# Gathers without a memset between them, and extra bfloat16 products in the edge sums of a graph network kernel

## The diff under test

The memset and the wait for it behind each gather and each late scatter are gone, as are the waits for landings two back in the sort and in the early gathers; the two scatter semaphores become one. TensorE waits for the one-hot matrix, the copied weights, ScalarE's half and VectorE's half at every group. In the narrow stages it also makes, after each product, a product of a bfloat16 identity with 500 broadcast bfloat16 columns into a PSUM bank that nothing reads, and 16 of these before the first group; the wide stage and the one beside the scan make none.

```diff
--- before.py
+++ after.py
@@ -1752,22 +1752,18 @@
     def __init__(self, G, s, later):
         self.G, self.now = G, FE - later
         self.rows, self.place = s.sb("edge_rows", [128, F, 4], I32), s.sb("edge_place", [128, F], I32)
-        self.scattered, self.fetched = [s.sem(f"scattered{j}") for j in range(2)], s.sem("fetched")
-        self.rest, self.rested = s.sb("rest", [128, 256]), s.sem("rested")
+        self.scattered, self.fetched = s.sem("scattered"), s.sem("fetched")
 
     def send(self, pool, f):
         pool.indirect_dma_start(self.G.sorted[:, :], bass.IndirectOffsetOnAxis(ap=self.place[:, f:f + 1], axis=0),
-                                self.rows[:, f, :], None).then_inc(self.scattered[f % 2], 16)
+                                self.rows[:, f, :], None).then_inc(self.scattered, 16)
 
     def gpsimd(self, pool):
         for f in range(self.now, FE):
             self.send(pool, f)
-            pool.memset(self.rest[:, :], 0.0).then_inc(self.rested, 1)
-            pool.wait_ge(self.rested, f - self.now + 1)
 
     def sync(self, sp):
-        for j in range(2):
-            sp.wait_ge(self.scattered[j], 16 * len(range(j, FE, 2)))
+        sp.wait_ge(self.scattered, 16 * FE)
         sp.dma_start(self.G.edges[:, :, :], self.G.sorted[0:ET * 128, :].rearrange("(p j) w -> p j w", p=128)).then_inc(self.fetched, 16)
         sp.wait_ge(self.fetched, 16)
 
@@ -1872,8 +1868,6 @@
                 for f in range(scatter.now):
                     if f % FB == 0:
                         pool.wait_ge(placed, f // FB + 1)
-                    if f >= 2:
-                        pool.wait_ge(scatter.scattered[f % 2], 16 * (f // 2))
                     scatter.send(pool, f)
 
             @block.tensor
@@ -2229,8 +2223,6 @@
                     pool.dma_start(dT[:, g, :, :], fill[at:at + TT * 128, :].rearrange("(t q) h -> t q h", t=TT)).then_inc(dload, 16)
                 if sums:
                     for g in range(sums.slots):
-                        if g >= 2:
-                            sums.landed(pool, g - 2)
                         sums.gather(pool, g)
 
             @block.sync
@@ -2431,12 +2423,12 @@
 class EdgeSums:
 
 
-    def __init__(self, G, s, table, W, H, TW, acc, slots, room=None, bank=0, banks=None, split=None):
+    def __init__(self, G, s, table, W, H, TW, acc, slots, room=None, bank=0, banks=None, split=None, clock=True):
         self.G, self.table, self.W, self.H, self.TW, self.acc, self.slots = G, table, W, H, TW, acc, slots
         self.HT = TW.shape[2] if H else 0
         self.WH = W + self.HT
         self.wide = self.WH > 512
-        self.bank = bank
+        self.bank, self.clock = bank, clock and not self.wide
         self.banks = banks or (3 if self.wide else 5)
         self.C = W // H if H else W
         self.split = split or (0 if H <= 1 else H // 2)
@@ -2446,7 +2438,6 @@
             self.R = room[:, 0:slots * self.WH].rearrange("p (u w) -> p u w", u=slots)
         self.hot = [s.sb(f"hot{j}", [128, TB, P]) for j in range(HB)]
         self.got = [s.sem(f"got{j}") for j in range(slots)]
-        self.rest, self.rested = s.sb("rest", [128, 32]), s.sem("rested")
         self.summed, self.put, self.hot_done, self.tails, self.low, self.high = [s.sem("edge_" + x) for x in (
             "summed", "put", "hot", "tails", "low", "high")]
 
@@ -2456,8 +2447,6 @@
             pool.wait_ge(self.summed, g - self.slots + 1)
         pool.indirect_dma_start(self.R[:, u, 0:self.W], None, self.table[:, :],
                                 bass.IndirectOffsetOnAxis(ap=self.G.edges[:, g, 0:1], axis=0)).then_inc(self.got[u], 16)
-        pool.memset(self.rest[:, :], 0.0).then_inc(self.rested, 1)
-        pool.wait_ge(self.rested, g + 1)
 
     def landed(self, eng, g):
         eng.wait_ge(self.got[g % self.slots], 16 * (g // self.slots + 1))
@@ -2513,12 +2502,14 @@
     def tensor(self, pe, g):
         u, k, half, b = g % self.slots, g % self.banks, self.WH // 2, g // TB
         hot = self.hot[b % HB][:, g % TB, :]
-        if g % TB == 0:
-            pe.wait_ge(self.low if self.split else self.tails if self.H else self.hot_done, b + 1)
+        pe.wait_ge(self.hot_done, b + 1)
+        if self.H:
+            pe.wait_ge(self.tails, b + 1)
+            pe.wait_ge(self.high, g + 1)
+        if self.split:
+            pe.wait_ge(self.low, b + 1)
         if not self.H:
             self.landed(pe, g)
-        elif g % 2 == 0:
-            pe.wait_ge(self.high, g + 2)
         if g >= self.banks:
             pe.wait_ge(self.put, g - self.banks + 1)
         if self.wide:
@@ -2527,6 +2518,13 @@
         else:
             mm = pe.matmul(self.G.PS[0:P, self.bank + k, 0:self.WH], hot, self.R[:, u, :], start=True, stop=True)
         mm.then_inc(self.summed, 1)
+        if self.clock:
+            keep_clock(pe, self.G)
+
+
+def keep_clock(pe, G):
+
+    pe.matmul(G.PS[:, 6, 0:4 * P], G.ident_b[:, :], G.iota_b[:, :].unsqueeze(1).to_broadcast([128, 4, P]), start=True, stop=True)
 
 
 def aggregate(nc, G, sums, early=0, own=None, ranking=None):
@@ -2581,6 +2579,8 @@
             def _(pe):
                 if ranking:
                     ranking.tensor(pe)
+                for _ in range(0 if sums.wide else 16):
+                    keep_clock(pe, G)
                 for g in range(ET):
                     sums.tensor(pe, g)
 
@@ -3206,7 +3206,7 @@
         edge_weights(nc, G, AL, H, TW, False, True, None)
 
         def beside(stage):
-            return EdgeSums(G, stage, table, W, H, TW, acc, 20, room, bank=6, banks=2, split=1)
+            return EdgeSums(G, stage, table, W, H, TW, acc, 20, room, bank=6, banks=2, split=1, clock=False)
         with Stage(nc) as s2:
 
             xc, z = s2.sb("xc", [128, KD, NC]), s2.sb("z", [128, KD, NC])
```

## The computation

```python
def _segment_sum(src, seg, n):
    return jax.ops.segment_sum(src, seg, n)

# block 3 (blocks 1 and 2 have attention of the same kind; block 0 has no attention weights)
proj = (x @ gat_w.T).reshape(n, NH, FOUT)
e = jax.nn.leaky_relu(s_src[src] + s_tgt[tgt], 0.2)
exp_e = jnp.exp(e - jnp.max(e))
denom = jax.ops.segment_sum(exp_e, tgt, num_segments=n)
attn = exp_e / (denom[tgt] + 1e-16)
agg = jax.ops.segment_sum(proj[src] * attn[:, :, None], tgt, num_segments=n)
```

## The kernel as it stood

| | us |
|---|---|
| median of 3 executions | 10343.22 |
| lowest, highest | 10330.69, 10353.55 |
| the profiled execution | 10353.55 |
| its span in the profile | 10351.8 |

### One profiled run, no edit

The page is one execution under the profiler, slowest core; times in us unless marked ns, Lnnn a source line. Parts: engine busy times, 40 slices in busy tenths (PEclk is TensorE's granted clock), DMA queues, the critical chain, the costliest instruction groups (busy, mean ns, idle before and its releaser), DMA issues. The chain is left out here.

```text
span 10351.8 us, 94405 instructions
## 1 busy us (share of the span) xinstructions
PE 6476.0 (63%) x25974; PEld 4022.6 (39%) x25974; DVE 5081.0 (49%) x10547; ACT 2679.4 (26%) x6047; POOL 4106.1 (40%) x6219
## 2 busy tenths in 40 slices
PE   6848455798477545468965544654854677537756
PEld 6724233344454423247743223322442333213334
DVE  7832365322777544531147554445563888543121
ACT  0112000222344223212224331331232555212211
POOL 2625477001288357420044764770121555110111
PEclk5569666899698756679976665666876899768868
DMA  4200233010366333214423324330030222210012
GB/s 107 62 5 10 68 91 87 29 37 31 105 173 169 84 110 91 57 33 165 164 69 101 90 71 119 92 89 4 15 105 27 64 68 68 69 48 8 7 62 78
DMA packets 440723, 758.81 MB, mean 73 GB/s; under 512 B 172573, under 2 KB 268795, under 8 KB 437521
## 3 DMA queue, kind: packets, MB, share of 16 engines
q0 software_dynamic: 182080, 437.26, 15.6%
q1 hardware_dynamic: 239987, 295.32, 9.0%
q10 hardware_dynamic: 18136, 20.19, 0.6%
HBM read 669.59 MB, written 82.56 MB: 73 GB/s over the span
## 5 line engine op out<-in xcount | busy, mean ns | idle before, releaser
L2457 POOL DMA_INDIRECT R<-table,edges x1248 | 1288.1, 1032 | 638.5 <-POOL rest L2459 190.1
L2511 DVE TENSOR_TENSOR acc<-acc,PS 125x256 f32 (+3 forms) x1664 | 704.8, 424 | 1193.6 <-PE PS L2528 621.0
L2528 PE MATMUL PS<-R,hot 128*125 128x256 f32 (+1 forms) x1664 | 687.7, 549 | 484.3 <-issue 248.1
L2528 PEld LDWEIGHTS PS<-R,hot 128*125 128x125 f32 x1664 | 373.2, 257 | 798.0 <-issue 616.6
L2471 ACT ACTIVATE R<-R,TW 128x128 f32<-128x128 f32 (+1 forms) x1248 | 493.9, 431 | 709.3 <-DMA R<-table,edges 691.1
L2276 PE MATMUL PS<-S,hotT 125*128 125x100 bf16 (+1 forms) x6240 | 364.8, 219 | 476.5 <-DVE hotT L2383 409.3
L2526 PE MATMUL PS<-R,hot 128*125 128x258 f32 x1664 | 463.0, 436 | 192.0 <-DVE acc L2509 170.2
L2457 POOL DMA_INDIRECT xx<-table,edges x416 | 426.1, 1024 | 310.7 <-PE PS L2528 239.8
L1759 POOL DMA_INDIRECT sorted_edges<-edge_rows,edge_place x391 | 402.4, 1029 | 327.3 <-DVE edge_place L1997 113.5
L2457 POOL DMA_INDIRECT room<-table,edges x416 | 418.1, 1005 | 262.7 <-PE PS L2528 110.8
L2276 PEld LDWEIGHTS PS<-S,hotT 125*128 125x128 bf16 x6240 | 316.6, 113 | 525.5 <-DVE hotT L2383 376.0
(11 more groups left out here) (719 smaller groups left out, 13634.4 us busy)
## 6 DMA issues: line engine op xcount, KB each, us to landing
rowb<-slo_row SPq DMA_DIRECT2D x260, 250.0 KB
W<-in_L_ffn_W1p SPq DMA_DIRECT2D x32, 1024.0 KB
W<-in_L_ffn_W2p SPq DMA_DIRECT2D x32, 1024.0 KB
near<-dst_row SPq DMA_DIRECT2D x98, 256.0 KB
R<-table,edges POOLq DMA_INDIRECT x1248
W<-in_L_ffn_w SPq DMA_DIRECT2D x16, 1024.0 KB
hib<-hi_mask SPq DMA_DIRECT2D x260, 50.0 KB
g<-gate_rows POOLq DMA_DIRECT2D x8, 1568.0 KB
```

The lines of the kernel that those rows point to most:

```text
L2457: pool.indirect_dma_start(self.R[:, u, 0:self.W], None, self.table[:, :], bass.IndirectOffsetOnAxis(ap=self.G.edges[:, g, 0:1], axis=0)).t ...
L2511: v.tensor_tensor(to, to, self.G.PS[0:P, self.bank + k, 0:self.WH], ALU.add).then_inc(self.put, 1)
L2528: mm = pe.matmul(self.G.PS[0:P, self.bank + k, 0:self.WH], hot, self.R[:, u, :], start=True, stop=True)
```

## Expected

GpSimd was taken to set the pace. Narrow stages -170 us, wide stage -30, stage beside the scan 0, sort -50 and later scatters -20 gave 10343 - 270 = 10073 us; predicted 10070 us, range 9930 to 10250.

## Timing with the edit

New time over old: 1.033, so slower.

| | before | after |
|---|---|---|
| median of 3 executions, us | 10343.22 | 10682.89 |
| lowest, highest, us | 10330.69, 10353.55 | 10681.89, 10693.84 |
| span in the profile, us | 10351.8 | 10685.8 |

The changed kernel is slower: ratio 1.033, 95% interval 1.0311 to 1.0349, some 340 us. First the lines of the page after the change: busy time of the engines, then groups of instructions (busy us, mean ns of one | idle us of the engine before them, and who ended it).

A forecast was written before the change was run, and what follows sets the result against it.

The forecast's parts named there:

- the finer waits of TensorE: TensorE's added waits at every group: said to be on events already past, with no time counted for them.
- The scatters of the sort: In the sort GpSimd waits 81 us for landings two scatters back and ends last; -50 us of it counted.
- the late ones: The 126 later scatters, behind the sort: each loses a memset, -20 us together.
- GpSimd's 81 us of waits for landings: In the sort, GpSimd's waits for landings two scatters back; 50 us of the 81 were to be saved.
- The 0.30 us gap: Between two scatters of the sort without memset; expected to stay, so a gather costs some 1.25 instead of 1.36 us.
- GpSimd's pitch: Four narrow stages, about 1,550 gathers: GpSimd sets the pace, 0.11 us saved per gather, -170 us.
- The wide stage: Wide stage of 416 gathers in 640 us, partly held by VectorE: -30 us.
- The early gathers: Gathers issued before a stage's sums; the narrow stages' 170 us counted only gathers beyond them, with no term for these.
- The added product: One bfloat16 product per narrow gather, at most 0.59 us; more clock granted, TensorE stays below 1.25 us per gather.
- The way to a slower kernel that was named: Narrow stages: clock not raised, TensorE needs about 1.6 us per gather and bounds, end near 10500 us; slower: chance 0.13.

## Afterwards

### Why the prediction was wrong

The main cause of the 3.3% is that TensorE's progress reaches the other engines late while GpSimd issues indirect DMAs with only some 0.3 us between them: one semaphore increment in 11.2 us beside the late scatters, where the kernel before had one in 1.50 us. With the memset, its wait and the waits for landings put back behind and before the scatters alone, the increments came every 1.50 us again and 229 of the 340 us came back: on one chip the sort took 681 us instead of 821 to 830, and the mixing stage behind it 328 us up to its first gather instead of 428 to 430. With the same put back at the gathers alone, 52 us came back: the three stretches in which early gathers run beside the edge weights got some 86 us shorter, and the sums 32 us longer. Without the added products 18 us came back, which the intervals do not tell from nothing. That makes 299 of 340 us if the three simply add up, which no run shows; the 41 us left are open, and the finer waits of TensorE, said to be for events already past, were never put back alone.

- **The scatters of the sort were to give 50 us, the late ones 20 us.** They cost 128 and 103 us. This is the step that failed at the greatest cost: the prediction took GpSimd's 81 us of waits for landings as time lost on the path that ends last, and the memset as work that nobody needs. It priced GpSimd alone. In the sort the other engines need TensorE's results every 3 to 4 us, and with the waits in place they had come in time. The stretch from 330 us on, by 10 us (busy us of TensorE, its weight loads, VectorE, ScalarE, GpSimd, then clock, DMA share, GB/s), after the change:

```profile
330.00:340.00 10.00, 2.95 (x20) 2.85 (x20) 1.94 (x10) 0.00 (x0) 7.56 (x9) 0.50 0.13 28
340.00:350.00 10.00, 0.00 (x0) 0.00 (x0) 0.56 (x3) 0.60 (x1) 4.38 (x5) 0.50 0.02 1
```

  and before it:

```profile
330.00:340.00 10.00, 8.64 (x58) 8.39 (x57) 8.66 (x40) 1.79 (x3) 5.31 (x5) 0.50 0.27 59
```

  GpSimd takes a batch of 28 scatters in one run, from 309 to 346 us, and for most of it the three engines that rank the edges stand still; they go on at 349.3 us, 3.7 us after the last has been issued. The DMA engines are less loaded than before the change in the same 10 us (share 0.13 against 0.27), so it does not look like congestion there.

- **The same wait stood in the trace of the kernel before, and was not read.** The last 75 scatters of its sort found their landings past and ran 1.26 us apart, but for a few pauses. VectorE waited through them for products that TensorE had recorded by 550 us:

```profile
593.56 0.95 POOL L1759 DMA_INDIRECT sorted_edges<-edge_rows,edge_place  x1 [0.31 <-issue]
```

```profile
603.07 0.48 DVE L1740 COPY O<-PS 128x16 f32<-128x16 f32 x5 [94.31 <-remote]
```

  The 0.30 us gap was read off scatters of this kind as the price of an unpaced one. The 94 us beside it were its other half. The kernel with the scatters put back as before shows more of it, as its last scatters also ran 1.26 us apart:

```profile
498.10 12.10 PE L1733 MATMUL PS<-A,Wt 128*128 128x8 f32 x56
```

```profile
536.73 0.96 POOL L1759 DMA_INDIRECT sorted_edges<-edge_rows,edge_place  x1 [2.22 <-issue]
```

```profile
537.48 0.48 DVE L1740 COPY O<-PS 128x16 f32<-128x16 f32 x5 [36.60 <-remote]
```

  All 56 of these products are recorded as started by 509.8 us, yet VectorE goes on 27.7 us later, just behind a 2.2 us pause of GpSimd. In the kernel before the same 56 products take until 549.8 us (45 us), and VectorE's copy comes 53 us behind the last of them. So the kernel before probably lost time by this too: VectorE got the products 66 us later than here, and the sort took 27 us longer. That is a reading of two traces from two chips, not an experiment.

- **GpSimd's pitch was said to set the pace of the narrow sums, 1.36 us falling to 1.25, for 170 us.** The pitch fell as said: the median distance of two gathers is 1.25 us in the changed kernel. The mean did not: 1.456 us before and 1.446 after in the first narrow stage, and the four narrow sums together grew by 28 us. The step that failed is that GpSimd's pitch bounds these sums. On one chip, the memset and its wait put back behind the gathers made the four narrow sums only 16 us longer (2336.5 against 2320.5 us), where 170 us would have been expected; leaving out the added products made them 19 us shorter. A ring of 24 slots stands between GpSimd and TensorE in this stage. Counted from gathers issued less additions started, 19 slots were taken at a gather of the first narrow stage before (median), and 23 after: GpSimd had only about five slots of room before its readers would stop it, and has one now. This is the timeline of one such stop in the second of the narrow stages, VectorE, then TensorE, then GpSimd:

```profile
4209.33 0.42 DVE L2500 TENSOR_TENSOR acc<-acc,PS 125x257 f32 x1 [0.50 <-PE PS L2519]
...
4216.07 0.42 DVE L2500 TENSOR_TENSOR acc<-acc,PS 125x257 f32 x1 [5.60 <-remote]
4219.27 0.42 DVE L2500 TENSOR_TENSOR acc<-acc,PS 125x257 f32 x1 [2.78 <-PE PS L2519]
```

```profile
4210.67 0.59 PE L2519 MATMUL PS<-h,hot 128*125 128x257 f32 x2
4211.10 0.38 PE L2527 MATMUL PS<-iota_b,ident_b 128*128 128x500 bf16 x1
4216.64 1.19 PE L2519 MATMUL PS<-h,hot 128*125 128x257 f32 x2 [5.16 <-DVE acc L2500]
```

```profile
4215.84 0.94 POOL L2448 DMA_INDIRECT h<-table,edges  x1 [0.39 <-remote]
4219.40 0.94 POOL L2448 DMA_INDIRECT h<-table,edges  x1 [2.62 <-remote]
```

  TensorE makes products 0.64 us apart, as far as its five PSUM banks reach, and stops at 4211 us. VectorE should add them at once, but waits until 4216. By the trace's record of semaphores TensorE's counter moves at 4209.19 and 4215.58 us, and then by five in 0.2 us from 4219.14 on, when GpSimd has stopped for want of a slot. So what the memset's removal gives GpSimd is mostly lost again in waits for a slot. That this is why the mean pitch stayed is read from the traces; no run shows these sums with a prompt TensorE.

- **The wide stage was to give 30 us.** It gave 13 to its last addition, and with the memset and wait put back behind the gathers it was 16 us longer than a kernel without them on the same chip. Right in kind, half in size.

- **The early gathers were left out of the sum.** They run beside the edge weights, where TensorE's products and VectorE's work wait for each other in turn. Unpaced, 48 of them took 59 us instead of 131 in the first such stage, and the stage then ended its edge weights 30 us later; over the three stages the loss is 90 us.

- **The added product was to stay in TensorE's slack and to raise the clock.** The clock part held: the granted clock of the first narrow stage rose from 0.65 to 0.76. The product takes 0.38 us at the higher and 0.62 us at the lower level. It was nearly free, not free: without it the kernel is 0.2% faster, less than the intervals tell apart, and the narrow sums in the traces are 19 us shorter. The way to a slower kernel that was named, TensorE made the bound by this product near 10500 us, named the right engine, but not what holds it.

What holds TensorE back is not settled. In the mixing stage one increment every 11.2 us goes with 16 of its instructions, 8 weight loads and 8 matmuls, which would be 0.70 us for each. The traces show two things. TensorE's instructions can come late themselves: beside the last scatters of the sort in the kernel before, the recorded starts of 56 small products spread over 45 us, many of them 0.7, 1.4 or 2.8 us apart, where the changed kernel makes the same 56 in 12 us when no scatter runs. And its progress can be heard late: with the scatters put back as before, these 56 products were all recorded within 12 us and VectorE still waited 27.7 us more. Whether these are one mechanism stays open. The Trainium skill, "Perfetto Trace Analysis", section Tensor Engine Instruction, says that TensorE's recorded start is that of its operand prefetch, that its end is an estimate, and that the semaphore is updated only once PSUM has acknowledged the bytes. This trace agrees in that an increment can come behind the recorded end: 17 us lie between a recorded end in the mixing stage and the activation that waited for it. What made it that long is not shown. The Trainium skill, "SBUF — State Buffer", section SBUF: two separate sides, says that TensorE never waits on anyone at its SBUF port and that only VectorE and GpSimd share a pair; by that rule unpaced scatters should not hold TensorE up at that port. The runs show that they hold it up all the same, one increment in 11.2 us instead of 1.50; whether at that port or elsewhere, no run shows.

### What to carry to other kernels

Before a pause, a dummy write or an early wait of one engine is removed, look in the trace for a place where that engine already runs without it, and read there what all the other engines do, not only its own pitch. A wait in the profile that is put down to "remote", to "issue" or to a DMA long finished is a wait for something the profile does not name; compare its end with the end of another engine's run of instructions. And a producer whose ring is nearly full has little to win from a shorter pitch, however steady that pitch is: here 0.11 us less at each gather gave 16 us in four stages, and not 170.

### What the runs showed of the hardware

- While GpSimd issued indirect DMAs 1.26 us apart (0.96 us of work, 0.30 us gap), TensorE's semaphore increments in the mixing stage came one in 11.2 us, where they come every 1.50 us otherwise. It is not the same everywhere: with the scatters put back as before, 56 small products ran in 12 us beside unpaced scatters, and only the news of them came 27.7 us late. ScalarE showed no such delay in the one place looked at: in the sums its increments came 1.1 to 1.4 us apart between 4210.3 and 4215.3 us, right in TensorE's gap of 6.4 us.
- It goes with the gap: typical gaps of 0.30, 0.40 and 0.61 us between two scatters gave 431.7, 393.5 and 328.5 us for the same stage. A gap of 0.6 us at every eighth gave 427.7 us.
- The gathers' own transfers do not look late: the next recorded write to a gather's semaphore by its DMA comes 1.49 us after the end of the issue in the first narrow stage (median), and 1.46 us before the change.
